# Moving the fp4 quantisation of the FFN weights from beside the state scan to before and during the inverse, in a gated-delta-rule layer on eight cores

**Profile.** One profiled execution on the slowest core, in us unless ns is written; L12 is line 12 of the kernel. 1 busy time (PEld: TensorE's weight loads), 2 busy tenths in 40 slices (PEclk: granted clock), 3 DMA queues, 4 the chain that ended last, 5 costly groups with the idle time before them and its releaser, 6 DMA issues.

```text
span 85.3 us, 2728 instructions; the slowest of 8 cores (80.5 to 85.3 us)
## 1 busy us (share of the span) xinstructions
PE 67.3 (79%) x1177; PEld 49.0 (58%) x1177; DVE 48.3 (57%) x194; ACT 26.8 (31%) x62; POOL 21.5 (25%) x28
## 2 busy tenths in 40 slices
PE   5980190999999999999999997659965739998290
PEld 3650150987776666686777674448645525486170
DVE  0400990269189775648490533396178990899810
ACT  6000171038511540068022020044369943200220
POOL 1000005700000630005508769960040000029000
PEclk9999655555699999999999999985899995699999
DMA  0977996100000000000000000000000000000002
GB/s 12 102 96 122 295 229 250 55 0 0 4 0 8 0 8 0 8 8 0 8 0 8 0 8 0 8 0 4 0 0 8 4 0 0 0 0 0 0 0 62
DMA packets 1436, 2.78 MB, mean 33 GB/s; under 512 B 272, under 2 KB 912, under 8 KB 1424
## 3 DMA queue, kind: packets, MB, share of 16 engines
q1 hardware_dynamic: 1424, 2.61, 14.0%
HBM read 2.48 MB, written 0.13 MB: 31 GB/s over the span
## 4 chain that ended last, share of the span: by engine, by line
PE 44%; DVE 23%; DMA 14%; POOL 8%; ACT 3%; issue 2%; SPq 2%; DVEq 0%
DMA const_sb<-const 14%; PE bank L565 14%; PE bank L559 8%; PE bank L595 4%; POOL w_big L416 3%; POOL w_r L418 3%; POOL w_q L420 3%; PE bank L776 2%; PE bank L829 2%; ACT L528 2%; DVE acc L899 1%; PE bank L816 1%; DVE hh L1201 1%; PE bank L794 1%; DVE h_pw L1140 1%
## 5 line engine op out<-in xcount | busy, mean ns | idle before, releaser
L565 PE MATMUL bank<-idle 128*128 128x256 bf16 x194 | 29.7, 302 | 5.5 <-DVE h L862 4.2
L565 PEld LDWEIGHTS bank<-idle 128*128 128x128 bf16 x194 | 18.9, 107 | 11.9 <-DVE h L862 4.5
L380 POOL TENSOR_TENSOR w_tap<-w_in_sb,rows_sb 128x256 f32<-128x256 f32 x4 | 2.8, 722 | 12.9 <-DMA rows_sb<-rows 12.9
L595 PE MATMUL bank<-w_tap,hT 128*128 128x256 f32 x16 | 5.8, 512 | 0.0
L595 PEld LDWEIGHTS bank<-w_tap,hT 128*128 128x128 f32 x16 | 4.1, 264 | 0.8
L429 POOL TENSOR_TENSOR h_big<-h_xs,h_pw 128x352 f32<-128x352 f32 x1 | 0.8, 848 | 13.2 <-DVE h_pw L1143 13.2
L776 PE MATMUL bank<-const_sb,w_q 128*128 128x128 f32 x9 | 2.1, 384 | 2.5 <-DVE ub L1120 1.5
L385 POOL TENSOR_TENSOR en<-n_up,const_sb 128x256 f32<-128x256 f32 x1 | 0.7, 726 | 11.1 <-DVE n_up L968 11.1
L1064 DVE TENSOR_TENSOR state<-grow,bank 128x64 f32<-128x64 f32 x6 | 1.3, 221 | 3.8 <-PE bank L726 3.8
L851 DVE SCALAR_TENSOR_TENSOR xg<-x_sb,mv,ln_rows_sb 128x128 f32<-128x128 f32 x2 | 0.6, 349 | 4.5 <-DMA ln_rows_sb<-ln_rows 4.5
L776 PEld LDWEIGHTS bank<-const_sb,w_q 128*128 128x128 f32 x9 | 1.5, 195 | 2.9 <-DVE ub L1120 1.6
(11 more groups left out here) (258 smaller groups left out, 144.1 us busy)
## 6 DMA issues: line engine op xcount, KB each, us to landing
late_sb<-late SPq DMA_DIRECT2D x1, 768.0 KB, 11.5
rows_sb<-rows SPq DMA_DIRECT2D x1, 614.0 KB, 11.4
w_in_sb<-w_in SPq DMA_DIRECT2D x1, 388.0 KB, 8.5
const_sb<-const SPq DMA_DIRECT2D x1, 322.0 KB, 12.2
ln_rows_sb<-ln_rows SPq DMA_DIRECT2D x1, 192.0 KB, 7.4
x_sb<-x SPq DMA_DIRECT2D x1, 128.0 KB, 2.4
out<-out_sb SPq DMA_DIRECT2D x2, 64.0 KB, 1.5
cols_sb<-cols SPq DMA_DIRECT2D x1, 5.0 KB, 11.7
```

The costliest lines, as they stand in the source:

```text
L380: pool.tensor_tensor(w_tap[:, i, :], w_in[:, V_AT:V_AT + HV], rows[:, at:at + HV], ALU.mult).then_inc(taps_ready, 1)
L565: mm(bank[:, b, -JUNK:], idle[:, 0:P], idle[:, :], start=True, stop=True)
L595: return mm(bank[:, 5 + t, 0:HV], hT[:, t * P + i:t * P + i + P], w_tap[:, i, :], start=(i == 0), stop=(i == CONV - 1))
```

**Starting point.**

- time, median of 3 runs: 86.98 us (86.2 to 87.77)
- the profiled execution: span of the slowest core: 85.3 us (its eight cores 80.5 to 85.3)
- mean granted TensorE clock of that core: 0.880 of full speed
- busy: PE, DVE, ACT, POOL: 67.3, 48.3, 26.8, 21.5 us
- chain that ended last: PE, DVE, DMA, POOL: 44%, 23%, 14%, 8%
- inverse, from first n2 junk to last u product: 27.85 to 42.28 us
- weight steps: `w_amax` / `w_scale` / `w_inv` / `w_inv`: 42.56 to 45.01 us (1.34, 0.20, 0.60, 0.20)
- `w_xs` / first `w_pw` / second `w_pw`: 2.15 at 45.09 / 0.75 at 48.48 / 0.46 at 49.27 us
- `w_big` / `w_q`: 2.37 at 49.81 / 2.15 at 54.70 us
- `og` on VectorE, both tiles: 58.24 to 59.00 us

**Computes.**

```python
def fp4_quant_dequant(x):                       # blocks of 16 along the last axis
    scale = jnp.maximum(jnp.max(jnp.abs(xb), axis=-1, keepdims=True) / 6.0, 1e-12)
    idx = jnp.searchsorted(_MID, jnp.abs(xb / scale))
    return (_GRID[idx] * jnp.sign(xb / scale) * scale).reshape(shape)

def step(S, inp):                               # delta rule, over the tokens
    q_t, k_t, v_t, g_t, b_t = inp
    S = S * jnp.exp(g_t)[..., None, None]
    kv = jnp.einsum('bhk,bhkv->bhv', k_t, S)
    S = S + k_t[..., :, None] * ((v_t - kv) * b_t[..., None])[..., None, :]
    return (S, jnp.einsum('bhk,bhkv->bhv', q_t, S))

x = x + attn(layernorm(x))      # q, k, v by projection, causal conv, silu; then the delta rule, norm, gate, Wo, gelu(W2)
h = layernorm(x)
x = x + fp4_linear(silu(fp4_linear(h, w_gate)) * fp4_linear(h, w_up), w_down)
```

**Patch.** The VectorE steps `w_amax`, `w_scale`, `w_inv` now stand between the last convolution tap of k and the decay scan, and the two `w_pw` steps after `b_up`, ahead of the inverse's transposes. On GpSimd `w_xs` stands first after the value taps, `w_big` after `l_up`, `w_r` and `w_q` between the products that make `rhs` and `k_end`. The transposes of the first two weight matrices stand in the last round of the inverse (`u`), one matrix ahead of each tile's products, in the place of four junk products each; their PSUM banks change from 5 and 6 to 1 and 3, and ScalarE copies them out ahead of `wk`. The third matrix is transposed where it was. The junk of the next round writes bank 0 instead of 1.

```diff
--- before.py
+++ after.py
@@ -51,6 +51,7 @@
 
 KEEP = {"n2": 4, "f": 4, "qk": 4, "x8": 3, "g": 4, "g2": 4, "u": 4, "wk": 6, "p": 6, "grow": 6, "aw": 6, "og": 6, "y": 21, "h": 36}
 JUNK = 256
+W_BANKS = (1, 3, 7)
 
 
 K_AT, Q_AT, V_AT, G_AT, AB_AT = 0, KEY, 2 * KEY, 2 * KEY + HV, 2 * KEY + 2 * HV
@@ -380,45 +381,45 @@
                 pool.tensor_tensor(w_tap[:, i, :], w_in[:, V_AT:V_AT + HV], rows[:, at:at + HV], ALU.mult).then_inc(taps_ready, 1)
 
 
+            pool.wait_ge(winv_ready, 1)
+            pool.tensor_tensor(by_block(w_xs[:, :]), wf[:, :, :].rearrange("p c (g k) -> p (c g) k", k=BLOCK),
+                               spread(w_inv[:, :], BLOCK), ALU.mult).then_inc(wxs_ready, 1)
+
             pool.wait_ge(const_in, 16)
             pool.wait_ge(nup_ready, NT)
             pool.tensor_tensor(flat(e_up), flat(n_up), per_block(const["eye"]), ALU.add).then_inc(e_ready, 1)
 
             pool.wait_ge(kk_taken, 2)
             pool.tensor_tensor(flat(l_up), flat(b_up), per_block(const["past8"]), ALU.mult).then_inc(l_ready, 1)
+
+            pool.wait_ge(wpw_ready, 1)
+            st.did(pool.tensor_tensor(w_big[:, :], w_xs[:, :], w_pw[:, :].bitcast(BF16), ALU.add))
 
             pool.wait_ge(ktok_ready, 1)
             pool.wait_ge(gamma_ready, 1)
             pool.tensor_tensor(rhs[:, :, :, VD:].rearrange("p t h e -> p (t h) e"), flat(k_tok), spread(col(gamma), KD), ALU.mult)\
                 .then_inc(rhs_ready, 1)
-            pool.wait_ge(klen_ready, 1)
-            pool.wait_ge(vg_ready, NT)
-            for t in range(NT):
-                pool.tensor_tensor(rhs[:, t, :, 0:VD], vg[:, t, 0, :, :], spread(k_len[:, t, :], VD), ALU.mult).then_inc(rhs_ready, 1)
-
+            st.wait()
+            st.did(pool.tensor_tensor(w_r[:, :], w_big[:, :], w_pw[:, :].bitcast(BF16), ALU.subtract))
             pool.wait_ge(ds_ready, 1)
             pool.tensor_tensor(flat(k_end), flat(k_tok), spread(d_s[:, :, :, C - 1].rearrange("p t h -> p (t h)"), KD), ALU.mult)\
                 .then_inc(kend_ready, 1)
+            st.wait()
+            pool.tensor_tensor(w_q[:, :, :].rearrange("p c (g k) -> p (c g) k", k=BLOCK), by_block(w_r[:, :]),
+                               spread(w_scale[:, :], BLOCK), ALU.mult).then_inc(wq_ready, 1)
+
+            pool.wait_ge(klen_ready, 1)
+            pool.wait_ge(vg_ready, NT)
+            for t in range(NT):
+                pool.tensor_tensor(rhs[:, t, :, 0:VD], vg[:, t, 0, :, :], spread(k_len[:, t, :], VD), ALU.mult).then_inc(rhs_ready, 1)
 
             pool.wait_ge(gend_ready, 1)
             pool.tensor_tensor(g_eye[:, :, :], spread(g_end[:, :], KD), const["eye"].unsqueeze(1).to_broadcast([P, NC, KD]), ALU.mult)\
                 .then_inc(geye_ready, 1)
 
-            pool.wait_ge(winv_ready, 1)
-            pool.tensor_tensor(by_block(w_xs[:, :]), wf[:, :, :].rearrange("p c (g k) -> p (c g) k", k=BLOCK),
-                               spread(w_inv[:, :], BLOCK), ALU.mult).then_inc(wxs_ready, 1)
-
             for t in range(NT):
                 pool.tensor_tensor(gw[:, t, :, :], vg[:, t, 1, :, :],
                                    rows[:, ROWS["o_norm_w"]].unsqueeze(1).to_broadcast([P, H, VD]), ALU.mult).then_inc(gw_ready, 1)
-
-            pool.wait_ge(wpw_ready, 1)
-            st.did(pool.tensor_tensor(w_big[:, :], w_xs[:, :], w_pw[:, :].bitcast(BF16), ALU.add))
-            st.wait()
-            st.did(pool.tensor_tensor(w_r[:, :], w_big[:, :], w_pw[:, :].bitcast(BF16), ALU.subtract))
-            st.wait()
-            pool.tensor_tensor(w_q[:, :, :].rearrange("p c (g k) -> p (c g) k", k=BLOCK), by_block(w_r[:, :]),
-                               spread(w_scale[:, :], BLOCK), ALU.mult).then_inc(wq_ready, 1)
 
             pool.wait_ge(x1_ready, NT)
             for t in range(NT):
@@ -498,6 +499,9 @@
             act.wait_ge(late_in, 16)
             act.activation(w2g[:, :], w2[:, :], ACT.Identity, scale=cols[:, LN2_G:LN2_G + 1]).then_inc(w2g_ready, 1)
             act.activation(spare[:, 1:2], idle[:, 0:1], ACT.Sqrt)
+            for j in range(2):
+                act.wait_ge(wt_mm, j + 1)
+                act.activation(wgu[:, j, :], bank[:, W_BANKS[j], 0:FFN], ACT.Copy).then_inc(wt_ready, 1)
 
             for t in range(NT):
                 act.wait_ge(wk_mm, t + 1)
@@ -513,9 +517,6 @@
             act.wait_ge(ms_ready, 2)
             act.activation(col(sd_o), col(ms_o), ACT.Sqrt, scale=-2.0).then_inc(sd_ready, 1)
 
-            for j in range(2):
-                act.wait_ge(wt_mm, j + 1)
-                act.activation(wgu[:, j, :], bank[:, 5 + j, 0:FFN], ACT.Copy).then_inc(wt_ready, 1)
             for t in range(NT):
                 act.wait_ge(og_mm, t + 1)
                 act.activation(ogT[:, t, :, :].rearrange("p c k -> p (c k)"), bank[:, t, 0:HV], ACT.Copy).then_inc(ogT_ready, 1)
@@ -535,7 +536,7 @@
             act.activation(sd_3[:, :], var_3[:, :], ACT.Sqrt, scale=-2.0).then_inc(sd_ready, 1)
             act.activation(spare[:, 3:4], idle[:, 0:1], ACT.Silu)
             act.wait_ge(wt_mm, 3)
-            act.activation(wdn[:, :, :].rearrange("p c f -> p (c f)"), bank[:, 7, 0:FPAD], ACT.Copy).then_inc(wt_ready, 1)
+            act.activation(wdn[:, :, :].rearrange("p c f -> p (c f)"), bank[:, W_BANKS[2], 0:FPAD], ACT.Copy).then_inc(wt_ready, 1)
             for t in range(NT):
                 act.wait_ge(y_mm, t + 1)
                 act.activation(yT[:, t, :], bank[:, t, 0:P], ACT.Copy).then_inc(yT_ready, 1)
@@ -558,6 +559,11 @@
                         r = chunk_rows(c)
                         last = mm(out[r, h, :], left_t[r, t, h, :], right[r, t, h, :], start=True, stop=True, tile_position=(c * C, c * C))
                 return last
+
+            def turn_weight(j):
+                for c in range(WCH):
+                    last = nc.tensor.transpose(bank[:, W_BANKS[j], c * P:(c + 1) * P], w_q[:, j * WCH + c, :], ident)
+                last.then_inc(wt_mm, 1)
 
             def keep_warm(n, b):
 
@@ -683,15 +689,17 @@
                 pe.wait_ge(gup_ready, t + 1)
                 keep_warm(KEEP["g2"], 4 + t)
                 on_blocks(t, half(t, "a", 2 * C), g_low, xg8).then_inc(g2_mm, 1)
-            for t in range(NT):
+            pe.wait_ge(wq_ready, 1)
+            for t in range(NT):
+                turn_weight(t)
                 pe.wait_ge(g2_ready, t + 1)
-                keep_warm(KEEP["u"], 6 + t)
                 on_blocks(t, half(t, "b"), g2_low, y_up).then_inc(u_mm, 1)
 
             pe.wait_ge(rhs_ready, 1 + NT)
+            pe.wait_ge(gend_ready, 1)
             for t in range(NT):
                 pe.wait_ge(u_inv_ready, t + 1)
-                keep_warm(KEEP["wk"], 1)
+                keep_warm(KEEP["wk"], 0)
                 on_blocks(t, bank[:, 4 + t, 0:H * (VD + KD)].rearrange("p (h e) -> p h e", h=H), u_inv, rhs).then_inc(wk_mm, 1)
 
             pe.wait_ge(kend_ready, 1)
@@ -711,6 +719,7 @@
 
             for t in range(NT):
                 pe.wait_ge(wk_ready, t + 1)
+                pe.wait_ge(wt_ready, 2)
                 keep_warm(KEEP["p"], 0)
                 last = to_features(t, bank[:, 0:4, :], lambda r, t, h: wk[r, t, h, VD:], lambda r, t, h: ka[r, t, h, :])
             last.then_inc(p_mm, 1)
@@ -771,15 +780,6 @@
             mm(bank[:, 7, 0:D], const["mean"], w2g[:, :], start=True, stop=True)
             mm(bank[:, 7, D:2 * D], cols[:, LN2_B:LN2_B + 1].to_broadcast([P, P]), w2[:, :], start=True, stop=True).then_inc(w2_mm, 1)
 
-            def turn_weight(j):
-                for c in range(WCH):
-                    last = nc.tensor.transpose(bank[:, 5 + j, c * P:(c + 1) * P], w_q[:, j * WCH + c, :], ident)
-                last.then_inc(wt_mm, 1)
-
-            pe.wait_ge(wq_ready, 1)
-            pe.wait_ge(state_ready, NC - 2)
-            turn_weight(0)
-            turn_weight(1)
             keep_warm(KEEP["og"], 4)
 
 
@@ -795,13 +795,11 @@
                 last.then_inc(enc_mm, 1)
             pe.wait_ge(w2c_ready, 2)
 
-            pe.wait_ge(wt_ready, 1)
             for t in range(NT):
                 pe.wait_ge(x1_ready, t + 1)
                 nc.tensor.transpose(bank[:, 4 + t, 0:P], x1[:, t, :], ident).then_inc(x1_mm, 1)
             for t in range(NT):
                 pe.wait_ge(x1T_ready, t + 1)
-                pe.wait_ge(wt_ready, 2)
                 mm(bank[:, 6 + t, 0:D], x1T[:, t, :], w2c[:, :], start=True, stop=True).then_inc(u2_mm, 1)
             pe.wait_ge(ub_ready, NT)
             turn_weight(2)
@@ -937,6 +935,15 @@
             st.wait()
             tap(0, 2, 0).then_inc(k_conv, 1)
 
+            v.wait_ge(late_in, 16)
+            st.did(v.tensor_reduce(w_amax[:, :], by_block(late[:, FFN_AT:FFN_AT + NW]), AX_X, ALU.max, apply_absolute_value=True))
+            st.wait()
+            st.did(ts(w_scale[:, :], w_amax[:, :], 1.0 / 6, 1e-12, ALU.mult, ALU.max))
+            st.wait()
+            st.did(v.reciprocal(w_inv[:, :], w_scale[:, :]))
+            st.wait()
```

(30 more changed lines are left out.)

**Estimate beforehand.** In the triangular inverse VectorE, ScalarE and TensorE hand small blocks round, so holding VectorE up moves the end. Delays of 7.95 us less 1.5 of waits give 6.45; + 0.45 - 1.0 = +5.9, so 92.9; predicted 92.6 us, range 88.8 to 96.0.

**Outcome.** Slower: a run takes 9.4% more time than it did.

| | before | after |
|---|---|---|
| time, median | 86.83 us | 95.4 us |
| ratio, 95% interval | | 1.094 (1.084 to 1.104) |
| profiled execution, span of the slowest core | 85.3 us | 92.6 us |
| granted TensorE clock of that core | 0.880 | 0.853 |
| busy: PE, DVE, ACT, POOL | 67.3, 48.3, 26.8, 21.5 us | 68.7, 54.7, 26.8, 21.8 us |

The times are medians over all executions and the ratios compare fast executions alone, since any kernel has some slower ones in which part of the cores show a lower clock; so a ratio may differ from the quotient of two medians by up to 1%.

The account below looks back on a forecast made before the run.

Parts of the forecast that it names:

- scale steps ahead of the scan: Before the decay scan: amax, scale and inverse (2.45 us) enter a VectorE wait of 2.09 us, costing +0.4 us.
- decay mask behind `w_xs`: VectorE's decay mask would stand still until GpSimd's `w_xs` instruction ends, +1.4 us.
- gamma behind `w_big`: VectorE's gamma product would wait for GpSimd's `w_big` instruction to end, +1.35 us.
- k_len step behind `w_r`: VectorE's Newton steps for k_len would wait for GpSimd's `w_r` instruction to end, +2.2 us.
- next one behind `w_q`: The next Newton step for k_len on VectorE would wait for GpSimd's `w_q` instruction, +1.4 us.
- the two power-of-two steps: VectorE's two weight steps, standing before the transposes of the inverse, would add 1.2 us.
- waits of VectorE that these delays fill: Waits VectorE already has there for ScalarE and TensorE (0.61 and 0.96 us) would take up about 1.5 us.
- scan to the first combination after x8, all in all: In the inverse: VectorE's holds and power-of-two steps, less its existing waits; 6.45 us without the 0.4 before the scan.
- transposes instead of junk in the last round: Last round of the inverse on TensorE: weight transposes of 0.77 us replace junk of 0.54, twice, +0.45 us.
- weight transposes no longer ahead of `og`: Transposes and junk keeping TensorE busy until 59.73 us go; `og` is ready near 58.6 to 59.0, about 1.0 us back.
- TensorE's clock in the inverse: Idle TensorE could lower its clock on top of the summed delays; no size was given.

**Why the prediction was right.**

The forecast was 92.6 us (88.8 to 96.0), slower, from a sum that gave 92.9; measured were 95.4 us. Its direction and its mechanism were right; the clock of TensorE, for which it had no price, is what it fell short by, and one of its smaller terms came out by luck. The main cause is the one that it named: the quantisation steps of 2.15 to 2.37 us on GpSimd now run while VectorE has products with both operands in SBUF on the path of the inverse, and each such product stands still until the GpSimd instruction ends. Four products lose 6.5 us by it, and the inverse reaches its first combination after the round x8 5.8 us later. With those GpSimd steps cut to 16 columns, and all else as in the change, the kernel took 1.009 of the time before instead of 1.094.

The Trainium skill, in "SBUF — State Buffer", "Who interferes with whom", says that a VectorE instruction with two SBUF inputs contends with a GpSimd instruction that reads SBUF, and that the second to start waits for all of the first instead of sharing; the products here ended 0.01 to 0.03 us after the GpSimd instruction where they had eight columns, and the `ka` product with an operand in PSUM went through in 0.38 us beside it.

The steps of the forecast, one by one (the slowest core of each trace):

| step | forecast | measured |
|---|---|---|
| scale steps ahead of the scan | +0.4 us | about +0.3: the scan starts 0.59 us after TensorE began its last two sums (22.95 to 23.54) instead of 0.32; +0.3 to +1.3 over the eight cores |
| decay mask behind `w_xs` | +1.4 | 1.88 instead of 0.42: +1.46 |
| gamma behind `w_big` | +1.35 | 1.63 instead of 0.17: +1.46 |
| k_len step behind `w_r` | +2.2 | 2.29 instead of 0.17: +2.12 |
| next one behind `w_q` | +1.4 | 1.63 instead of 0.16: +1.47 |
| the two power-of-two steps | +1.2 | 0.75 + 0.86: +1.6 |
| waits of VectorE that these delays fill | -1.5 | -2.3: 8.1 us of held and added time make 5.77 |
| scan to the first combination after x8, all in all | 6.45 - 0.4 = +6.05 | 10.77 to 16.54 us: +5.77 |
| transposes instead of junk in the last round | +0.45 | about -0.1: 0.48 us for three transposes against 0.54 for four junk products, twice |
| weight transposes no longer ahead of `og` | -1.0 | second `u_inv` to first copy of `og`: 17.83 to 16.84 us, -0.99, in part by the clock (below) |
| TensorE's clock in the inverse | no price | about +3.7 on the slowest core, far less on three others |

The waits of VectorE took up 2.3 us where 1.5 had been put, which hides what the power-of-two steps cost more. Beyond that, three terms were misread or missed. The transposes in the last round had been priced by a row of the kernel before, 1.54 us for six; but that stretch, 56.90 to 60.20 us, ran at a granted clock of 0.50. At full clock three take 0.48 us. So this term had the wrong sign, by some 0.5 us.

The gain of 1.0 us at the end of the scan over states was read from the same slow stretch, and its number came true partly by luck. The one core of the kernel before that had full clock there needed 16.84 us from the second `u_inv` to the copy of `og`, as much as the kernel after, with the transposes in their old place. With the GpSimd steps cut short, and a granted clock of 0.50 there, it was 17.22. So the new order gives some 0.6 us at the lower clock and nothing at full clock; the other 0.4 of the 0.99 is the clock, which was 0.50 there before and 1.00 after.

The largest of the three is the clock. The forecast said that an idle TensorE could lower it, and gave no number. From the four junk products of the round g to the end of round g2 the kernel before needs 35.31 to 40.36 us, the kernel after 40.85 to 49.64, 3.7 us more for the same work, at a granted clock of 0.51 instead of 1.00. It is a follow-up cost of the stalls: TensorE waited 1.76 us for the held VectorE ahead of the round x8 and 1.02 us ahead of the round g, and the clock fell between the two (1.00 until 39 us, 0.63 from 39 to 40, the second wait ending at 40.85). With junk products put into these two waits, and the stalls left as they are, that stretch was back at full clock and the kernel at 1.064 instead of 1.094. With the GpSimd steps short, the inverse of the slowest core ran at full clock without any further junk.

The stalls cost the same on every core, the clock does not. From the scan to the first combination after x8 all eight cores of the kernel after need 16.5 us; from the scan to the second `u_inv` they need 24.4 to 27.9, and with the junk in the waits seven need 24.1 and one 24.4. The three cores that lost little clock there (24.4 to 24.5 us) were slower behind it: from the copy of `og` to the end they need 26.3 to 26.4 us, the slowest core 24.3.

The sum of the two profiled spans (two different cores, each the slowest of its trace) closes: +9.29 us from the scan to the second `u_inv` (of it 5.77 up to x8 and 3.52 behind it, which is the clock less the cheaper transposes), -0.99 to the copy of `og`, -0.79 from there to the end, and -0.21 for a scan that came earlier on that core, are +7.3, as 85.3 and 92.6 us say. With the -0.79 goes another clock: the gate and up products of the kernel before ran at 0.62, those after at 1.00. The medians lie 8.6 apart, 1.3 more than the two profiled spans; 1.0 of it is that the profiled execution of the kernel after was the shortest of its four, 94.36 us against the median of 95.4, and no trace shows where the longer ones lost their time.

That the work of VectorE itself is not the cause is shown by the same cut of the GpSimd steps: the early scale and power-of-two steps were all there. They keep the interval from scan to second `u_inv` 1.1 us longer (18.61 to 19.71), and on that core the scan starts 0.7 us late (1.04 us after TensorE began its last two sums, instead of 0.32); the new place of the transposes takes 0.6 back (17.22 us instead of 17.83). That leaves 1.2 us, within the interval of the measured 0.9% (0.3 to 1.5%). That the engines do not share a bandwidth is shown by splitting each GpSimd step in four: GpSimd then worked longer in all (2.80 us instead of 2.37 for the first sum), yet the held products fell from 1.63 and 2.29 us to 0.26 and 0.54, and the kernel took 1.027 of the time before. What was not tried is to put the four VectorE products elsewhere or to take one operand of each from PSUM; that the kind of operand decides rests on the traces alone, where a product with one operand in PSUM took 0.38 us beside the last GpSimd step and a transpose of one SBUF tensor 0.40 us beside the first sum.

**What to carry to other kernels.**

An idle engine isn't free room. Before work is moved onto GpSimd beside a chain on VectorE, look for chain steps with two SBUF operands: each can wait for a whole GpSimd instruction, whatever its own size, and the longest instruction sets the loss, so long ones belong beside other VectorE work (here, by the traces, steps with an operand in PSUM) or in pieces (here 1.027 of the time before instead of 1.094). A stall of one engine can be priced twice if TensorE waits for it, once as the wait and once as the clock that it loses; and a duration that is to be carried to another stage must first be read with the granted clock of its own, as two terms of this forecast show.

**What the runs showed of the hardware that was not expected.**

The hold works in both directions. The first power-of-two step of VectorE began at 30.24 us, ahead of the `l_up` product of GpSimd at 30.40, and that product took 1.17 us instead of the 0.72 of the kernel before (1.17 also with the long GpSimd steps cut or split); the second power-of-two step, begun at 31.02 while it ran, took 0.86 us instead of 0.46. Those two VectorE steps have one tensor operand, uint16. An integer step of eight columns with a single operand took 0.58 us between the pieces of the split GpSimd steps, against 0.17. The Trainium skill, in the same section of "SBUF — State Buffer", counts tensor_scalar among the operations that can enter a two-port mode and then contend; these durations fit that, and no trace names the mode.

And TensorE's clock stayed at the lower level through 8.79 us in which the engine was busy without a gap. In the same execution the slow stretch in these rounds was under 4 us long on cores 3, 6 and 7. In the kernel with junk products added into the two later waits of TensorE, it waited 1.6 to 1.9 us behind the held decay mask on all eight cores: six had a slow stretch between 24 and 34 us (the slowest core at 0.50 from 27.7 to 33.4), and cores 3 and 7 kept full clock. So a wait of under 2 us cost the clock on some cores and not on others, and no run shows what decides it.
